# A 1x1 convolution with a cosine-attention gate: conv on four 64x64 quarters, adds of two tiles, gathers from the first tile, scores between tiles

**Trace summary.** The page is one execution under the profiler, slowest core; times in us unless marked ns, Lnnn a source line. Parts: engine busy times, 40 slices in busy tenths (PEclk is TensorE's granted clock), DMA queues, the critical chain, the costliest instruction groups (busy, mean ns, idle before and its releaser), DMA issues.

```text
span 2141.1 us, 58208 instructions
## 1 busy us (share of the span) xinstructions
PE 1917.8 (90%) x23632; PEld 1164.3 (54%) x23632; DVE 1892.7 (88%) x1920; ACT 875.2 (41%) x1467; POOL 612.7 (29%) x725
## 2 busy tenths in 40 slices
PE   5877777877777889999999999999999999999997
PEld 5776766767677544444444444444444444444443
DVE  5877877878778599999999999999999999999998
ACT  0110101101102265555555555555555555555554
POOL 4765666666666111111111111111111111111100
PEclk9999999999999999999999999999999999999999
DMA  9999999999999389899999999999999999999985
GB/s 323 399 395 372 391 384 389 388 391 393 393 406 356 150 308 389 326 383 387 381 388 384 386 385 381 389 380 387 385 388 384 388 382 386 390 382 384 392 333 216
DMA packets 209270, 791.94 MB, mean 370 GB/s; under 512 B 16384, under 2 KB 16384, under 8 KB 209024
## 3 DMA queue, kind: packets, MB, share of 16 engines
q0 software_dynamic: 133248, 499.17, 62.7%
q1 hardware_dynamic: 75904, 290.97, 34.0%
HBM read 521.63 MB, written 268.44 MB: 369 GB/s over the span
## 4 chain that ended last, share of the span: by engine, by line
PE 45%; DVE 21%; DMA 15%; issue 10%; POOL 5%; ACT 2%; DVEq 1%; SPq 0%
PE banks L569 25%; PE banks L582 10%; DMA tiles_in<-in_x,run_of_row 10%; DVE turned_or_y L973 7%; PE banks L601 7%; DVE turned_or_y L759 6%; DVE piece_x L979 5%; DMA turned_or_y<-in_x,run_of_row 4%; POOL tiles_in L364 3%; PE banks L425 2%; ACT turned_or_y L710 2%; POOL turned_or_y L364 1%; DVE turned_or_y L957 1%; DMA turned_or_y<-in_x 1%; DVE turned_or_y L950 1%
## 5 line engine op out<-in xcount | busy, mean ns | idle before, releaser
L569 PE MATMUL banks<-piece_x,conv_w 128*128 128x512 f32 x2024 | 966.1, 600 | 0.0
L710 ACT ACTIVATE turned_or_y<-banks,conv_b 128x512 f32<-128x512 f32 x1024 | 703.5, 687 | 503.0 <-PE banks L569 489.9
L425 PE MATMUL banks<-turned_or_y 128*64 128x65 f32 x15360 | 524.8, 229 | 182.2 <-DVE turned_or_y L759 142.5
L973 DVE TENSOR_TENSOR turned_or_y<-turned_or_y,banks 128x1024 f32<-128x1024 f32 x512 | 613.6, 1208 | 54.7 <-ACT turned_or_y L710 53.8
L979 DVE TENSOR_TENSOR piece_x<-turned_or_y,piece_x 128x1024 f32<-128x1024 f32 x506 | 609.5, 1215 | 0.0
L425 PEld LDWEIGHTS banks<-turned_or_y 128*64 128x64 f32 x15360 | 492.8, 143 | 214.1 <-DVE turned_or_y L759 159.4
L759 DVE STREAM_TRANSPOSE turned_or_y<-tiles_in 128x2048 f32<-128x2048 f32 x180 | 415.1, 2308 | 123.1 <-DMA tiles_in<-in_x,run_of_row 60.2
L569 PEld LDWEIGHTS banks<-piece_x,conv_w 128*128 128x128 f32 x2024 | 343.6, 190 | 298.3 <-issue 176.2
L376 POOL DMA_DIRECT2D piece_x<-in_x x237 | 166.4, 702 | 1185.2 <-DMA out<-piece_x 1152.7
L364 POOL DMA_INDIRECT tiles_in<-in_x,run_of_row x354 | 331.8, 937 | 202.4 <-DVE turned_or_y L759 136.4
L601 PEld LDWEIGHTS banks<-turned_or_y,grams_or_select 128*128 128x128 f16 x2048 | 194.3, 98 | 348.7 <-issue 251.0
(11 more groups left out here) (106 smaller groups left out, 278.0 us busy)
## 6 DMA issues: line engine op xcount, KB each, us to landing
out<-piece_x SPq DMA_DIRECT2D x253, 1024.0 KB, 9.0
piece_x<-in_x POOLq DMA_DIRECT2D x237, 1024.0 KB, 9.7
piece_x<-in_x SPq DMA_DIRECT2D x8, 2048.0 KB
tiles_in<-in_x,run_of_row POOLq DMA_INDIRECT x354
tiles_in<-in_x SPq DMA_DIRECT2D x12, 256.0 KB, 5.8
tiles_in<-in_x POOLq DMA_DIRECT2D x3, 1024.0 KB, 7.4
out<-tiles_in SPq DMA_DIRECT2D x3, 1024.0 KB, 8.9
turned_or_y<-in_x,run_of_row POOLq DMA_INDIRECT x118
```

The costliest lines, as they stand in the source:

```text
L425: done = nc.tensor.matmul(gram_ps[h][d * C:(d + 1) * C, :], block[:, 0:C], block, start=first and j == 0, stop=last and j == BLOCKS // 2 - ...
L569: nc.tensor.matmul(y_ps[k], conv_w[:, p, :], x_of(i, u, p)[:, k * BANK:(k + 1) * BANK], start=True, stop=True).then_inc(conv_done, 1)
L710: nc.scalar.activation(y_sb[:, n % Y_SLOTS, k * BANK:(k + 1) * BANK], y_ps[k], ACT.Identity, bias=conv_b[:, p:p + 1], scale=1.0).then_inc( ...
L973: tt(y_sb[:, n % Y_SLOTS, :], y_sb[:, n % Y_SLOTS, :], gate_ps[n % 2], ALU.mult).then_inc(gated, 1)
```

**Timings so far.**

| | us |
|---|---|
| median of three runs | 2144.07 |
| the profiled execution, its own time | 2142.82 |
| its span | 2141.1 |
| TensorE matmul busy | 1917.8 (90%) |
| VectorE busy | 1892.7 (88%) |
| ScalarE busy | 875.2 (41%) |
| GpSimd busy | 612.7 (29%) |
| DMA moved | 791.94 MB, 370 GB/s over the span |

**Task.**

```python
def cosine_attention(x):
    f = x.reshape(B, C, H * W)
    colsum = f.sum(axis=2)
    score = jnp.einsum('bcn,bc->bn', f, colsum)
    norm = jnp.maximum(jnp.linalg.norm(score, axis=1, keepdims=True), EPS)
    return (score / norm).reshape(B, H, W)

def _L0_conv_ref(x, pw_w, pw_b):
    s = cosine_attention(x)
    y = jnp.einsum('bchw,oc->bohw', x, pw_w) + pw_b[None, :, None, None]
    s_ = cosine_attention(y)
    raise_sp = jax.nn.softmax(s_ - s, axis=0)
    att_score = jax.nn.sigmoid(s_ * (1.0 + raise_sp))[:, None, :, :]
    return y * att_score

x = x + _L0_conv_ref(_gn(x), L0_conv_pw_w, L0_conv_pw_b)   # _gn: 32 groups of 2 channels
```

**Patch.** In the piece stage the convolution of a pair becomes four matmuls on 64x64 quarters. The two of the first 512 pixels lie on the diagonal; the two of the last 512 pixels write the other image's lanes, so their sums come out with the halves crossed, in a bank of their own that alternates between two. ScalarE reads the crossed half with two instructions of 64 partitions, three outputs a pair in place of two. The next convolution waits for the first output alone, and that wait stands ahead of the last of the four gate spreads. VectorE adds two pairs with one instruction. In the gram stage the first four tiles come by gather too, behind one resident load, and most of GpSimd's clearing follows the first gather. The early coefficient steps move an image ahead, and the resident scores of the early pairs run between the tiles of the last image.

```diff
+    Y_OUTS = 3
-        y_ps = [banks[:, 5 + k, :] for k in range(HALVES)]
+        straight_ps = banks[:, 5, :]
+        crossed_ps = [banks[:, b, :] for b in (6, 0)]
...
-            load_first_tiles()
+            load_resident(0)
...
             pool.wait_ge(run_made, QUADS)
-            for t in range(IN_SLOTS, TILES):
+            gather_tile(0)
+            nc.gpsimd.memset(zeros[:, :], 0.0).then_inc(cleared, 1)
...
+            for t in range(1, TILES):
                 gather_tile(t)
...
+            units = [(r, p) for p in range(PAIRS_OF["early"][1]) for r in range(SLOTS)]
+            for k in range(TILES_PER):
+                counted_tile(B - 1, k)
+                if k == 0:
+                    pe.wait_ge(dve_coef, dve_at["score_w_3_early"])
+                    pe.wait_ge(resident_loaded, PAIRS_OF["early"][1] * DMA)
+                if k < SLOTS // 2:
+                    open_sums(resident_banks[k])
+                for unit in units[2 * (k - SLOTS // 2):2 * (k - SLOTS // 2) + 2] if k >= SLOTS // 2 else []:
+                    resident_scores(*unit)
             add_parts([B // 4 - 1])
-            resident_scores(0, "early")
             sums_by_group("late", 6)
-            resident_scores(1, "early")
             through_conv("late", 7)
             back_through_conv("late", 6)
-            resident_scores(2, "early")
...
             def conv(i, u, p):
                 n = u * PAIRS + p
+                if isinstance(i, int) and i == 0 and n < EARLY_Y:
+                    at_least(pe, y_ready, (n - 1) * Y_OUTS + 1)
                 for k in range(HALVES):
-                    at_least(pe, y_ready, i * (SLOTS * PAIRS * HALVES) + (n - 1) * HALVES + k + 1)
-                    nc.tensor.matmul(y_ps[k], conv_w[:, p, :], x_of(i, u, p)[:, k * BANK:(k + 1) * BANK],
-                                     start=True, stop=True).then_inc(conv_done, 1)
+                    pixels = slice(k * BANK, (k + 1) * BANK)
+                    for h in range(2):
+                        rows = slice(h * C, (h + 1) * C)
+                        if k == 0:
+                            sums = straight_ps[rows, :]
+                        else:
+                            sums = crossed_ps[n % 2][(1 - h) * C:(2 - h) * C, :]
+                        last = nc.tensor.matmul(sums, conv_w[rows, p, rows], x_of(i, u, p)[rows, pixels],
+                                                start=True, stop=True)
+                    last.then_inc(conv_done, 1)
...
                         for j in range(QUADS):
+                            if j == QUADS - 1:
+                                at_least(pe, y_ready, i * (SLOTS * PAIRS * Y_OUTS) + n * Y_OUTS + 1)
                             last = nc.tensor.matmul(gate_ps[n % 2][:, j * PART:(j + 1) * PART], select[:, j, p, :],
                                                     gate_rows[:, u % 2, :], start=True, stop=True)
...
+                at = slice(k * BANK, (k + 1) * BANK)
+                if k == 0:
+                    nc.scalar.activation(y_sb[:, n % Y_SLOTS, at], straight_ps, ACT.Identity,
+                                         bias=conv_b[:, p:p + 1], scale=1.0).then_inc(y_ready, 1)
+                    return
+                for h in range(2):
+                    rows, lanes = slice(h * C, (h + 1) * C), slice((1 - h) * C, (2 - h) * C)
+                    nc.scalar.activation(y_sb[rows, n % Y_SLOTS, at], crossed_ps[n % 2][lanes, :], ACT.Identity,
+                                         bias=conv_b_swapped[lanes, p:p + 1], scale=1.0).then_inc(y_ready, 1)
...
-                            at_least(act, added, i * (SLOTS * PAIRS) + n + 1 - Y_SLOTS)
+                            at_least(act, added, i * (SLOTS * STORES) + (n - Y_SLOTS) // STORE_PAIRS + 1)
...
-            LATE = (B - 1) * TILES_PER + 3
+            EARLY = (B - 2) * TILES_PER + 2
...
-                        tt(x_of(i, u, p), y_sb[:, n % Y_SLOTS, :], x_of(i, u, p), ALU.add).then_inc(added, 1)
+                        pairs = slice(g * STORE_PAIRS, (g + 1) * STORE_PAIRS)
+                        tt(x_of(i, u, pairs), y_sb[:, n % Y_SLOTS:n % Y_SLOTS + STORE_PAIRS, :], x_of(i, u, pairs),
+                           ALU.add).then_inc(added, 1)
                     for p in range(PAIRS):
                         gate(p)
-                        if p > 0:
-                            add(p - 1)
+                        if p % STORE_PAIRS == STORE_PAIRS - 1:
+                            add(p // STORE_PAIRS)
```

More of the change, by code:

```diff
@@ L81, in build_kernel @@
     DMA = 16
-    x_bc = x.rearrange("b (e c) h w -> b c e (h w)", e=CH)
     x_rows = x.rearrange("b c h w -> (b c) (h w)").rearrange("(p r) n -> r p n", r=P)
@@ L159, in build_kernel @@
         conv_b = sb("conv_b", [P, PAIRS])
+        conv_b_swapped = sb("conv_b_swapped", [P, PAIRS])
         sw = sb("sw", [P, 2, PAIRS])
@@ L235, in build_kernel @@
         cleared = sem("cleared")
-        tile_loaded = [sem(f"tile_loaded{i}") for i in range(IN_SLOTS)]
         tile_turned = sem("tile_turned")
@@ L249, in build_kernel @@
         resident_out = sem("resident_out")
+        bias_swapped = sem("bias_swapped")
         resident_squared = sem("resident_squared")
@@ L291, in _ @@
         def _(sp):
[L292 to L298, removed]
             def load_resident(pair):
@@ L313, in store_pieces @@
                     for g in range(STORES):
-                        at_least(sp, added, i * (SLOTS * PAIRS) + (u * PAIRS + (g + 1) * STORE_PAIRS))
+                        at_least(sp, added, i * (SLOTS * STORES) + (u * STORES + g + 1))
                         pairs = slice(g * STORE_PAIRS, (g + 1) * STORE_PAIRS)
@@ L328, in _ @@
                 sp.dma_start(b_col[half, :], bias).then_inc(weights_loaded, DMA)
-            for pair in range(PAIRS):
+            for pair in range(1, PAIRS):
                 load_resident(pair)
@@ L344, in _ @@
         def _(pool):
[L345 to L352, removed]
             for j in range(QUADS):
@@ L359, in gather_tile @@
             def gather_tile(t):
-                pool.wait_ge(tile_turned, t + 1 - IN_SLOTS)
+                at_least(pool, tile_turned, t + 1 - IN_SLOTS)
                 for e in range(CH):
@@ L369, in _ @@
             pool.wait_ge(run_made, QUADS)
-            for t in range(IN_SLOTS, TILES):
+            gather_tile(0)
+            nc.gpsimd.memset(zeros[:, :], 0.0).then_inc(cleared, 1)
+            nc.gpsimd.memset(x_t[:, :, :, :, C:G], 1.0).then_inc(cleared, 1)
+            nc.gpsimd.memset(w_pair[:, :], 0.0).then_inc(cleared, 1)
+            nc.gpsimd.memset(wt_pair[:, :], 0.0).then_inc(cleared, 1)
+            nc.gpsimd.memset(score_w[:, :], 0.0).then_inc(cleared, 1)
+            for t in range(1, TILES):
                 gather_tile(t)
@@ L412, in _ @@
         def _(pe):
-            def open_or_close(sums, opens):
-                return nc.tensor.matmul(sums, zeros[:, 0:P], zeros[:, 0:1].to_broadcast([P, sums.shape[-1]]),
-                                        start=opens, stop=not opens, skip_group_check=True)
             def gram_tile(h, tile, slot, first=False, last=False):
@@ L452, in _ @@
                 pair_gram(pair)
-            for h in range(2):
-                half_gram(B - 2, h, 0)
             def add_parts(fours):
@@ L469, in _ @@
             pe.wait_ge(weights_loaded, 6 * DMA)
-            add_parts(range(B // 4 - 1))
             def sums_by_group(when, bank):
@@ L487, in back_through_conv, with resident_scores, open_sums, counted_tile @@
                                  start=True, stop=True).then_inc(pe_coef, 1)
[L489 to L504, removed]
+            def resident_scores(r, p):
+                for j in range(QUADS):
+                    last = nc.tensor.matmul(resident_ps[r][j * QUAD:(j + 1) * QUAD, :],
+                                            score_w[:, p * 2 * B:(p + 1) * 2 * B],
+                                            piece_x[:, r, p, j * PART:(j + 1) * PART],
+                                            start=False, stop=(p == PAIRS - 1), skip_group_check=True)
+                if p == PAIRS - 1 and r % 2 == 1:
+                    last.then_inc(scores_summed, 2)
+            def open_sums(sums):
+                nc.tensor.matmul(sums, zeros[:, 0:P], zeros[:, 0:1].to_broadcast([P, sums.shape[-1]]),
+                                 start=True, stop=False, skip_group_check=True)
+            def counted_tile(image, k):
                 h = 0 if k < HALF_TILES[0] else 1
@@ L507, in _, with late_scores @@
                 if at == 0:
-                    pe.wait_ge(gram_kept, last_image * 2 + h - 1)
-                gram_tile(h, last_image * TILES_PER + k, (last_image * TILES_PER + k) % XT_SLOTS,
+                    pe.wait_ge(gram_kept, image * 2 + h - 1)
+                gram_tile(h, image * TILES_PER + k, (image * TILES_PER + k) % XT_SLOTS,
                           first=(at == 0), last=(at == HALF_TILES[h] - 1))
-                if k == 2:
```

(89 more changed lines are left out.)

**Predicted.** With TensorE no longer the limit, close sums for TensorE and ScalarE's loop, DMA and VectorE gave 21.3 us a piece. Savings of 26 us in pieces, 5 between stages and 2 at the start, 33 together, gave 2111 us (2085 to 2146).

**After the run.** The kernel now needs 5.6% more time.

The changed kernel took 2266.49 us (median of four runs, 2262.34 to 2271.23) against 2144.2 us, a ratio of 1.0561 with a 95% interval of 1.0543 to 1.0579: 122 us slower. The profiled execution spans 2260.7 us.

A forecast was written before the change was run, and what follows sets the result against it.

The forecast's parts named there:

- four 64x64 quarters run at once: Piece stage, TensorE's convolution: running four quarters at once should halve 1.89 us a pair to about 0.95 us.
- TensorE stops being the limit: Piece stage: with the convolution halved, TensorE, 99% busy before, no longer bounds a piece, but what comes next is close behind.
- adds of 2048 columns save 0.5 to 0.8 us a piece: Piece stage, VectorE: adding two pairs at once saves some 0.5 to 0.8 us of 20.7 us a piece.
- I expect 21.3 us a piece: Piece stage: each of 64 pieces takes 21.3 us in place of 21.7, so 64 x 0.4 = 26 us saved.
- VectorE (20.1 us): Piece stage: VectorE's multiplications, adds and small work, 20.7 us a piece, fall to about 20.1 with the larger adds.
- the loop of TensorE and ScalarE (21.4): Piece stage: first output gates the next convolution, two score blocks stand between; 6 x 2.2 + 2 x 4.1 gives 21.4 us.
- the DMA engines (21.1): Piece stage: 8.39 MB a piece need 21.1 us at 397 GB/s, the most moved in the gram stage.
- The rival named in the prediction: Piece stage: loop longer than counted, VectorE held up behind it; 22.2 us a piece, 2169 us; slower given 0.12.
- Between the stages and at the start: Before the piece stage: early resident scores leaving the chain save 5 us net, the start perhaps 2 us; 7 us together.

**Why the prediction was wrong.**

The main cause of the 122 us: adding two pairs with one instruction moves multiplications behind adds in VectorE's order. TensorE's gate spread of a pair needs the multiplication two pairs back, and the score blocks and the next convolution queue behind that spread. With one add after each multiplication the otherwise changed kernel took 2155.7 us in place of 2266.5; with the add of two merely cut into two adds in the same place it took 2246.9. So order alone is 91 us, and 111 us in all go with the adds. The four quarters of the convolution, with their three outputs a pair, cost 22 us without the adds of two. With the new convolution and the adds both put back the kernel took 2133.6 us, 10 us less than before: the other parts of the change were a small gain, and the piece stage lost 133 us.

Of these 133 us, about 45 went through TensorE's clock, by the profiled execution. TensorE stood idle 1.8 us in each piece for a late multiplication, and in 28 of 59 pieces its granted clock then fell to the 1.2 GHz level. The score block behind it took 2.9 to 3.5 us in place of 1.9, and the whole piece 24.69 us in place of 23.07. With either part of the change put back no piece was lowered. This is also why the two parts together cost 43 us more than the sum of each alone (68 and 22 us). Pieces at full clock still took 1.37 us more than the 21.70 us of the kernel with both put back, so the clock follows from the waits and is not the first cause.

Taken point by point:

- That four 64x64 quarters run at once and that TensorE stops being the limit was right: a pair's convolution took 1.03 to 1.09 us (0.95 forecast) where it took 1.88, and TensorE went from 99% to 76% busy.
- That adds of 2048 columns save 0.5 to 0.8 us a piece was mis-sized, and it was all that the forecast had for them: that they put multiplications later, it priced at nothing. That price was 111 us, 1.7 us a piece. An add of 1024 columns is recorded with 1.21 us, but the next instruction of VectorE starts 1.13 us after it; one of 2048 columns is recorded with 2.29 and followed after 2.21. The merge saves 2 x 1.13 - 2.21 = 0.05 us, 0.2 us a piece. VectorE's busy time a piece was 20.7 us before and 20.8 after, not 20.1. The Trainium skill, "VectorE: DVE Perf Modes", section on the TRN2 errata, has the latency exposed between instructions, so that "a single large tile pays it once"; the direction agrees, and the size here is the 0.05 us of the trace.
- The step that failed is "I expect 21.3 us a piece". It was made from the longest of three separate sums, those of VectorE (20.1 us), of the loop of TensorE and ScalarE (21.4) and of the DMA engines (21.1); 0.1 us was also lost between the loop's 21.4 and the 21.3. The parts of the loop were counted rightly for full clock: 2.13 us a pair (2.2 forecast) and 3.94 us beside a score block (4.1 forecast); with the clock lowered that second part was 5.15 us. But the engines hold each other by four output slots, two gate buffers and one queue each, and in the changed order none had the lead to work through the other's slow part. A piece took 23.72 us: 20.8 of VectorE's work and 2.9 in which it waited. In every variant run here VectorE's work was 20.7 to 20.9 us a piece, so its idle time makes the difference, from 1.0 us (2133.6 us) to 3.7 us (2316.3 us).
- The rival named in the prediction, a longer loop with VectorE held up behind it, had VectorE's starvation right and its price too low (22.2 us a piece), and it left out the other direction: TensorE held up behind VectorE. The trace has TensorE idle 1.8 us in each piece, at the end of it, for a multiplication; with an add after each multiplication it was 1.1 us.
- The quarters bring little in return. Before, a pair took TensorE 2.15 us where no score block stands; now it takes ScalarE three outputs, 3 x 0.71 = 2.13 us. The slowest part of their loop moved to another engine and kept its pace. With single adds the quarters cost 22 us more than the old convolution. With the adds of two, leaving out the third output alone (the crossed halves then stay crossed) brought 2266.5 down to 2181.9 us.
- Between the stages and at the start the forecast was 7 us. The first multiplication starts 5.3 us earlier, and with the whole piece stage put back the kernel took 2133.6 against 2143.4 us, so the forecast was near; the two terms were not measured apart, and the start of the first multiplication differs by up to 6 us among kernels with the same gram stage.
- The DMA engines did not bind in the changed piece stage: they moved 352 GB/s where they had moved 385, and no compute engine's wait for a load is among those listed.

The clock's share was in no term of the forecast. The Trainium skill, "TensorE: Matmul & The Clock Gate", Part 1, describes 1.2 and 2.4 GHz as the only two levels, with idleness leading to the lower. The trace has both levels and idleness ahead of the lower one, but the same 1.8 us of idle time stood ahead of score blocks at either level. With the adds of two beside the old convolution the clock read 1.00, and 68 us were lost all the same.

**What to carry to other kernels.**

When a bottleneck engine also releases others, its instruction order matters as much as its work: before merging two instructions, look at what each would have released, and which queue stands behind it. Price a merge by start-to-start distances in the trace, not by recorded durations. Where engines wait for each other in a ring with a few slots, the longest separate sum is only a lower bound; check whether the lead in slots covers the longest burst on each of them, here 3.9 us of score blocks. And look at the granted clock piece by piece where TensorE has come to wait: here an average of 0.97 stood for some 45 us of 133.

**What was not expected of the hardware.**

- Four float32 matmuls of 64x64 weights and 512 columns, on the four quarters of the array, took 1.03 to 1.09 us together, where two of 128x128 took 1.88.
- ScalarE's copy of 64 partitions by 512 took 683 ns, and that of 128 partitions 685 ns: halving the partitions saves nothing.
- The idle time of 1.8 us that comes once a piece was followed by the 1.2 GHz level in 28 of 59 pieces and by full clock in 31, in a nearly regular alternation.
- Between the stages TensorE's clock stood at the 1.2 GHz level (0.50 from 720 to 740 us; it was 0.97 before). The early resident scores no longer fill the gaps of the small steps there: from 700 to 720 us TensorE was busy 13.3 us in place of 17.6. The 32 small matmuls of the score forms took 3.14 us in place of 1.82 us. In the other six kernels with these steps the clock of this stretch read 0.50 to 0.76.
